# Routed rows scattered to expert regions group by group, and each slot of the expert stage fetched as contiguous rows

### What is the reference?

```python
x = x + attention(layernorm(x), wq, wk, wv)               # 16 heads, rotary positions
x = x + gated_cross_attention(layernorm(x), ctx, ctx)     # 8 heads, decay matrix, norm per head
z = layernorm(x)                                          # 2048 tokens x 128
top1 = argmax(z @ gate_W + gate_b, axis=-1)
for e in range(8):                                        # W1[e] 128 x 512, W2[e] 512 x 128
    mask = (top1 == e)[:, None]
    h = gelu((z * mask) @ W1[e] + b1[e])
    out += (h @ W2[e] + b2[e]) * mask
return x + out
```

### What was edited?

Rows no longer go to DRAM in token order. Each expert has a region of 2048 + 128 rows in `sorted_rows`, and a row now has 257 numbers: normalised row, residual row, token number. VectorE writes normalised rows straight into `srow`. `route` keeps running counts; three small matmuls (`ranks`) and three VectorE operations (`place`) give each row of a group its address, and GpSimd scatters the group's four tiles by four indirect DMAs (`scatter`). Once the totals are known, SyncE writes 128 zero rows behind the last row of each expert, at addresses that it loads from SBUF, and then fetches each slot with one plain DMA of 128 contiguous rows at a loaded address. The lists of tokens by small matmuls and the 23 indirect gathers are gone; the 23 output scatters stay, with their token numbers taken from the fetched rows. The ring of fetched rows is seven deep. Some loops over groups and all loops over slots are written out.

```diff
-ROW = 2 * D
+ROW = 2 * D + 1
+REGION = TOK + P
...
+    put("later", -1.0 * (r[:, None] >= col))
...
+        frow = yn_t_all[:, 0:ROWS_HELD * ROW].rearrange("p (s c) -> p s c", s=ROWS_HELD)
...
-            with sp.Fori(0, PAIRS) as p:
-                sp.wait_ge(rows_copied, p + 1)
-                sp.dma_start(normed_rows.rearrange("(t p) c -> p t c", p=P)[:, bass.ds(2 * p, 2)],
-                             srow[:, bass.ds(2 * p, 2)]).then_inc(rows_out, 16)
+            sp.wait_ge(zeros_set, 4)
+            sp.wait_ge(zero_at_ready, 1)
+            for e in range(E):
+                at = sp.value_load(zero_at[0:1, e:e + 1], min_val=0, max_val=E * REGION - P)
+                sp.dma_start(sorted_rows[bass.ds(at, P), :], zeros[:]).then_inc(zeros_out, 16)
+            sp.wait_ge(slot_at_ready, 1)
+            sp.wait_ge(rows_out, 16 * TILES)
+            sp.wait_ge(zeros_out, 16 * E)
+            for i in range(SLOTS):
+                s = i % ROWS_HELD
+                at = sp.value_load(slot_at[0:1, i:i + 1], min_val=0, max_val=E * REGION - P)
+                reach(sp, y_ready, i - ROWS_HELD + 1)
+                sp.dma_start(frow[:, s], sorted_rows[bass.ds(at, P), :]).then_inc(frow_in[s], 16)
...
+            def scatter(g):
+                pool.wait_ge(numbers_set, 1)
+                pool.wait_ge(dest_ready, g + 1)
+                if g < GROUPS - 1:
+                    pool.wait_ge(x2_ready, 2 * g + 2)
+                else:
+                    pool.wait_ge(x2_late, 1)
+                    pool.wait_ge(x2_ready, PAIRS - 1)
+                for t in range(g * G, g * G + G):
+                    pool.indirect_dma_start(sorted_rows, bass.IndirectOffsetOnAxis(ap=dest[:, t:t + 1], axis=0),
+                                            srow[:, t], None, bounds_check=E * REGION - 1,
+                                            oob_is_err=False).then_inc(rows_out, 16)
...
             pair(PAIRS - 1, 1, last=True)
+            scatter(0)
             add_heads(PAIRS - 1, 1, PAIRS, PAIRS - 1)
-            def gather(i, s):
-                pool.wait_ge(tile_token_set, i + 1)
-                apart(pool, pool_tick)
-                pool.indirect_dma_start(frow[:, s], None, normed_rows, bass.IndirectOffsetOnAxis(ap=tile_token[:, s:s + 1], axis=0),
...
                 pool.wait_ge(y_ready, i + 1)
-                apart(pool, pool_tick)
                 pool.indirect_dma_start(out_rows, bass.IndirectOffsetOnAxis(ap=tile_token[:, s:s + 1], axis=0),
                                         f_out[:, s, :], None, bounds_check=TOK - 1,
                                         oob_is_err=False).then_inc(out_done[s], 16)
-            nc.gpsimd.memset(frow[:], 0.0).then_inc(zeros_set, 1)
-            pool.wait_ge(zeros_set, 4)
-            pool.wait_ge(in_tile_ready, 1)
-            nc.gpsimd.tensor_tensor(number_in_tile[:, 1], in_tile[:], const("number_low").unsqueeze(2).to_broadcast([P, TILES, SLOTS]),
-                                    ALU.mult).then_inc(low_ready, 1)
-            for t in range(TILES - POOL_ROWS, TILES):
-                nc.gpsimd.tensor_scalar(in_row[:, t], nth_row[:], pos_row[:, t:t + 1], None, ALU.is_equal).then_inc(last_rows_ready, 1)
-            pool.wait_ge(rows_out, 16 * PAIRS)
-            for i in range(AHEAD):
-                gather(i, i)
-            with pool.Fori(0, ROUNDS) as k:
-                for s in range(RING):
-                    store(k * RING + s, s)
-                    gather(k * RING + s + AHEAD, (s + AHEAD) % RING)
-            for i in range(ROUNDS * RING, SLOTS):
+            for i in range(SLOTS):
                 store(i, i % RING)
...
-                copy(srow[:, bass.ds(2 * p, 2), 0:D], zn[:, pp]).then_inc(rows_copied, 1)
...
-                V.tensor_tensor(onehot[:, bass.ds(G * g, G), :], low, l_idx[:].unsqueeze(2).to_broadcast([P, G, E]),
-                                ALU.is_equal).then_inc(routed, 1)
+                k = vl.add(V.tensor_tensor(onehot[:, g % 2].rearrange("p e t -> p t e"), low, l_idx[:].unsqueeze(2).to_broadcast([P, G, E]),
+                                           ALU.is_equal))
+                vl.wait(dve, g, k)
+                V.tensor_tensor_scan(so_far[:, g % 2].rearrange("p e t -> p (e t)"), const("reset"),
+                                     onehot[:, g % 2].rearrange("p e t -> p (e t)"), 0.0, ALU.mult, ALU.add).then_inc(counted, 1)
+                V.tensor_scalar(region[:], l_idx[:], float(REGION), float(E * REGION), ALU.mult, ALU.add).then_inc(routed, 1)
                 vl.end()
+                if g < GROUPS - 1:
+                    dve.wait_ge(counted, g + 1)
+                    V.tensor_tensor(carried[:, (g + 1) % 2], carried[:, g % 2], so_far[:, g % 2, :, G - 1:G].to_broadcast([P, E, G]),
+                                    ALU.add).then_inc(carried_ready, 1)
+            def place(g):
+                dve.wait_ge(ranked, g + 1)
+                dve.wait_ge(routed, g + 1)
+                rank = rank_b[g][:, rank_at:rank_at + G * E].rearrange("p (e t) -> p t e", e=E)
+                step(V.tensor_tensor(mine[:], rank, onehot[:, g % 2].rearrange("p e t -> p t e"), ALU.mult))
+                step(V.tensor_reduce(rank_of[:], mine[:], X, ALU.add))
+                V.tensor_tensor(dest[:, g * G:g * G + G], rank_of[:], region[:], ALU.add).then_inc(dest_ready, 1)
...
+                    if t == 0 and there(g - 3):
+                        place(g - 3)
...
+            place(GROUPS - 3)
             route(GROUPS - 2)
+            place(GROUPS - 2)
             route(GROUPS - 1, source=last_logit_b)
-            def step(ins):
-                dve.wait_ge(vec_r, vr.add(ins))
-            dve.wait_ge(ranked, 1)
...
+            dve.wait_ge(totalled, 1)
+            count = total_b[:, 0:E]
+            vr.add(V.tensor_tensor(full[:], count.unsqueeze(2).to_broadcast([P, E, TILES]),
+                                   const("thr").unsqueeze(1).to_broadcast([P, E, TILES]), ALU.is_gt))
+            V.tensor_tensor(zero_at[:], count, const("e_region"), ALU.add).then_inc(zero_at_ready, 1)
+            dve.wait_ge(vec_r, vr.n)
             step(V.tensor_reduce(n_tiles[:], full[:], X, ALU.add))
             step(V.tensor_tensor_scan(end_tile[:], const("ones")[:, 0:E], n_tiles[:], 0.0, ALU.mult, ALU.add))
...
+            vr.add(V.tensor_tensor(start_tile[:], end_tile[:], n_tiles[:], ALU.subtract))
+            step(V.tensor_tensor(past, const("nth").unsqueeze(2).to_broadcast([P, SLOTS, E]),
+                                 end_tile[:].unsqueeze(1).to_broadcast([P, SLOTS, E]), ALU.is_ge))
+            vr.add(V.tensor_reduce(e_of[:], past, X, ALU.add))
+            vr.add(V.scalar_tensor_tensor(from_row[:], start_tile[:], -float(P), const("e_region"), ALU.mult, ALU.add))
+            step(V.scalar_tensor_tensor(rows_left[:], start_tile[:], float(P), count, ALU.mult, ALU.add))
+            step(V.tensor_tensor(its, const("e_high").unsqueeze(1).to_broadcast([P, SLOTS, E]),
+                                 e_of[:].unsqueeze(2).to_broadcast([P, SLOTS, E]), ALU.is_equal))
+            step(V.tensor_tensor(past, its, from_row[:].unsqueeze(1).to_broadcast([P, SLOTS, E]), ALU.mult))
+            step(V.tensor_reduce(slot_sum[:, 0], past, X, ALU.add))
+            step(V.scalar_tensor_tensor(slot_sum[:, 1], const("nth"), float(P), slot_sum[:, 0], ALU.mult, ALU.add))
+            V.scalar_tensor_tensor(slot_at[:], e_of[:], float(E), slot_sum[:, 1], ALU.is_lt, ALU.mult).then_inc(slot_at_ready, 1)
+            V.tensor_scalar(e_of_i[:], e_of[:], float(E - 1), None, ALU.min).then_inc(e_ready, 1)
+            step(V.tensor_tensor(its, its, rows_left[:].unsqueeze(1).to_broadcast([P, SLOTS, E]), ALU.mult))
+            dve.wait_ge(slot_at_ready, 1)
+            step(V.tensor_reduce(slot_sum[:, 1], its, X, ALU.add))
+            step(V.scalar_tensor_tensor(slot_sum[:, 0], const("nth"), -float(P), slot_sum[:, 1], ALU.mult, ALU.add))
+            step(V.tensor_scalar(valid[:], slot_sum[:, 0], const("row"), None, ALU.is_gt))
+            V.tensor_scalar(nobody[:], valid[:], -float(NOBODY), float(NOBODY), ALU.mult, ALU.add).then_inc(valid_ready, 1)
+            dve.wait_ge(valid_ready, 1)
...
+            def ranks(g):
+                to = rank_b[g][:, rank_at:rank_at + G * E]
+                flat = lambda a: a[:, g % 2].rearrange("p e t -> p (e t)")
+                pe.wait_ge(carried_ready, g + 1)
+                if g == 0:
+                    pe.wait_ge(routed, 1)
+                reach(pe, dest_ready, g - 1)
+                mm(to, ones_bf[:], flat(carried), stop=False)
+                pe.wait_ge(routed, g + 1)
+                mm(to, later_bf[:], flat(onehot), start=False, stop=False)
+                pe.wait_ge(counted, g + 1)
+                mm(to, ones_bf[:], flat(so_far), start=False).then_inc(ranked, 1)
+            def totals():
+                g = GROUPS - 1
+                to = total_b[:, 0:E]
```

(165 more changed lines are left out.)

93 lines of the change are left out of this document (22 added, 71 removed).

### Where does the old version spend its time?

One profiled execution on the slowest core, in us unless ns is written; L12 is line 12 of the kernel. 1 busy time (PEld: TensorE's weight loads), 2 busy tenths in 40 slices (PEclk: granted clock), 3 DMA queues, 4 the chain that ended last, 5 costly groups with the idle time before them and its releaser, 6 DMA issues.

```text
span 280.5 us, 6436 instructions
## 1 busy us (share of the span) xinstructions
PE 225.3 (80%) x1961; PEld 184.5 (66%) x1962; DVE 180.3 (64%) x512; ACT 147.9 (53%) x380; POOL 156.1 (56%) x151
## 2 busy tenths in 40 slices
PE   0869997899999999979998988825335998989971
PEld 0446775588878888767876876713224987878860
DVE  2769999997899778875547789888581122222210
ACT  1204737842454245944878879533104776667640
POOL 2259947059415930582246787743057477777752
PEclk9997999997999799997999999965555899999997
DMA  6499700100010001000000111111202122211000
GB/s 223 125 197 332 220 1 2 41 1 2 1 37 0 0 0 40 2 0 0 2 1 4 37 40 37 41 39 37 75 0 83 44 66 62 63 57 50 22 16 0
DMA packets 16830, 14.03 MB, mean 50 GB/s; under 512 B 7005, under 2 KB 13844, under 8 KB 16804
## 3 DMA queue, kind: packets, MB, share of 16 engines
q1 hardware_dynamic: 14964, 10.55, 13.3%
q0 software_dynamic: 1840, 3.16, 3.8%
HBM read 11.46 MB, written 3.60 MB: 54 GB/s over the span
## 4 chain that ended last, share of the span: by engine, by line
PE 40%; DVE 21%; issue 12%; DMA 11%; ACT 8%; POOL 5%; POOLq 1%; SPq 1%; DVEq 0%; ACTq 0%
PE bank L1355 33%; DMA out<-v_blk,tile_token 6%; DMA k_slot<-normed_rows,tile_token 3%; PE bank L1415 3%; DVE smax L969 2%; ACT qx_slot L611 2%; DVE prob L973 2%; DMA w_in<-in_L_attn_wv_w 2%; DVE xn L1156 2%; ACT prob L748 1%; POOL out L583 1%; DVE d_lhs L1189 1%; ACT d_rhs L610 1%; ACT kx_half L610 1%; POOL rot L420 1%
## 5 line engine op out<-in xcount | busy, mean ns | idle before, releaser
L1355 PE MATMUL bank<-k_slot,q_part 128*128 128x256 f32 x128 | 38.0, 425 | 3.2 <-DVE k_slot L1095 2.7
L619 ACT ACTIVATE prob<-prob 128x512 f32<-128x512 f32 x32 | 20.2, 630 | 31.3 <-DVE prob L973 31.0
L829 ACT ACTIVATE prob<-bank,b_t 128x128 f32<-128x128 f32 x92 | 26.3, 367 | 10.6 <-PE bank L1355 10.5
L583 POOL DMA_INDIRECT out<-v_blk,tile_token x23 | 23.2, 1008 | 13.0 <-DVE tile_token L1314 5.7
L576 POOL DMA_INDIRECT k_slot<-normed_rows,tile_token x23 | 23.7, 1032 | 8.6 <-issue 5.8
L1355 PEld LDWEIGHTS bank<-k_slot,q_part 128*128 128x128 f32 x128 | 23.7, 205 | 7.0 <-issue 4.4
L1324 DVE TENSOR_TENSOR v_blk<-bank,k_slot 128x128 f32<-128x128 f32 x23 | 6.7, 292 | 33.3 <-PE bank L1355 33.3
L610 ACT ACTIVATE prob_t<-bank 128x512 f32<-128x512 f32 x32 | 17.8, 594 | 19.5 <-PE bank L1415 19.3
L1355 PEld LDWEIGHTS bank<-v_blk,prob_t 128*64 128x64 f32 x512 | 21.9, 137 | 5.6 <-issue 4.4
L1355 PE MATMUL bank<-w_sb,prob 128*128 x184 | 24.9, 280 | 0.5 <-ACT prob L829 0.5
L969 DVE TENSOR_REDUCE smax<-bank 128x8 f32<-128x512 f32 x32 | 21.9, 685 | 5.2 <-PE bank L1355 5.1
(11 more groups left out here) (187 smaller groups left out, 508.3 us busy)
## 6 DMA issues: line engine op xcount, KB each, us to landing
w_sb<-in_L_ffn_W SPq DMA_DIRECT2D x1, 2048.0 KB, 10.5
normed_rows<-srow SPq DMA_DIRECT2D x8, 256.0 KB, 2.2
ctx_tok<-in_ctx SPq DMA_DIRECT2D x4, 256.0 KB, 2.7
ctx_v<-in_ctx SPq DMA_DIRECT2D x2, 512.0 KB, 7.5
xall<-in_x SPq DMA_DIRECT2D x1, 768.0 KB, 6.0
cst<-constants SPq DMA_DIRECT2D x1, 692.5 KB, 5.5
k_slot<-normed_rows,tile_token POOLq DMA_INDIRECT x23, 2.8
out<-v_blk,tile_token POOLq DMA_INDIRECT x23, 2.3
```

Of the source, the lines that this page charges most:

```text
L583: pool.indirect_dma_start(out_rows, bass.IndirectOffsetOnAxis(ap=tile_token[:, s:s + 1], axis=0), f_out[:, s, :], None, bounds_check=TOK - ...
L619: nc.scalar.activation(prob[:, i % 4], prob[:, i % 4], ACT.Exp, scale=HD ** -0.5).then_inc(exped, 1)
L829: o = nc.scalar.activation(f_hid[:, s, f], bank[s % 2][:, f], ACT.Gelu, bias=b1_t[:, bass.ds(e * FC + c, 1)])
L1355: mm = lambda o, a, b, start=True, stop=True: T.matmul(o, a, b, start=start, stop=stop, skip_group_check=True)
```

### How long did it take before?

| | before |
| --- | --- |
| median of 3 runs | 277.62 us (277.53 to 278.99) |
| the profiled execution, span | 280.5 us |
| busy over the span | PE 225.3, PEld 184.5, DVE 180.3, ACT 147.9, POOL 156.1 us |
| last one-hot rows end, first slot's transpose starts | 199.82 us, 212.97 us |
| last residual sum on VectorE starts | 272.46 us |
| `normed_rows` store, issue to landing | 2.2 us |
| indirect gather, scatter of a slot, issue to landing | 2.8 us, 2.3 us |
| expert numbers written, first ScalarE copy of weights that they choose | 210.46 us, 211.46 us |

### Did it help?

The kernel now needs 2.5% more time.

The changed kernel takes 284.76 us (284.43 to 285.22) against 277.57 us: a ratio of 1.0251, interval 1.021 to 1.0292, or 7.2 us slower. The forecast was 278.6 us, at most 284.5.

A forecast was written before the change was run, and what follows sets the result against it. GpSimd's indirect DMAs were taken to bound the slots before and TensorE after; +8 us between router and first slot and -7 in the slots gave about +1, so 278.6 us, between 273.5 and 284.5.

The forecast's parts named there:

- The sum is +8 at the turn and -7 in the slots: Whole kernel: 8 us added from router to first slot, 7 us saved in the 23 slots, about +1 us.
- the turn: The stretch from the router to the first slot, where the change was said to add 8 us.
- VectorE's work only, 1 to 2 us: Router to first slot: added operations of `route` and `place` on VectorE's chain cost 1 to 2 us more.
- Four scatters ahead of the last heads' sum: Before the routing: GpSimd's group 0 scatters cost 5.2 us, so VectorE's statistics come some 4 us later.
- Twelve scatters and eight zero writes: Behind the last routing: scatters land near 217, zeros near 218, first transpose at 220 to 222 instead of 213.
- Without gathers TensorE bounds the slots: The 23 slots: 2.2 us each instead of GpSimd's 2.6, some 52 us in all, saving about 7 us.
- The 59.5 us taken for the stage before: Slots of the kernel before: some 59.5 us from the first transpose to the last residual sum.
- The strongest way to the other side: Short address loads, faster scatters, slots at 2.2 us: the turn costs only 4 us, time 274 us; faster had chance 0.35.

### Why was the prediction wrong?

The chip's answer is +7.2 us. The main cause is that the moved work was put in front of other work in the streams of engines that were on the path there, so that this other work waited behind it. Three waits did it: TensorE stood 3.6 us in front of group 0's rank matmuls, VectorE 4.9 us behind group 0's four scatters on GpSimd, and the fetches waited for eight zero writes behind address loads on SyncE. With these three moved and all else kept, the kernel took 277.29 us, a ratio of 0.9967 (0.9878 to 1.0056) to the kernel before, against 1.0251 with them. (Its zero rows go to fixed addresses, which serves only inputs with 128 to 512 tokens for each expert.) Not every loss was gone then. By the traces the stages ahead of the first slot were still 6.1 us longer than before, 2.8 of them between the last logits and the first transpose, where twelve scatters stand in a queue; the slots and the end gave back 7.1 us.

- *"The sum is +8 at the turn and -7 in the slots."* The step that failed is what this sum leaves out: it gives cross-attention nothing. There, three rank matmuls stood in TensorE's stream ahead of the next tiles' matmuls, and TensorE waited there 3.62 us until VectorE had routed the group. The stretch between the last two operations of GpSimd that write `h_scale` in cross-attention grew from 7.23 to 10.88 us, or to 9.95 where the clock was full. With the ranks put before the last group's third tile and not its first it was 7.60 us, and the kernel took 282.3 us and not 284.8, though 0.8 us came back in the next stretch. The forecast had costed `route` and `place` as VectorE's work only, 1 to 2 us (the last group's routing did take 1.1 us longer), and never asked who waits for it. In the stages of two traces of like clock (the kernel before with two added setup operations, and the changed kernel), 3.6 us in cross-attention where nothing had been said, 9.4 and not 8 at the turn, 6.1 and not 7 given back in the slots and the end, and 0.3 ahead of all this make up the 6.2 us between the forecast and the result.
- *Four scatters ahead of the last heads' sum delay the statistics by some 4 us.* Right: the stretch that ends with the root of the last variances grew by 4.1 us. With the scatters behind that sum it was 3.7 us shorter again, and the kernel took 281.9 us.
- *Twelve scatters and eight zero writes, both ending near 215 to 218, put the first transpose at 220 to 222 instead of 213.* Right as a mechanism, slightly too small: scatters ended at 215.93, the zeros landed at 219.42, and the transpose came at 222.29. The whole turn cost 9.4 us (4.1, 1.1 and 4.2), where 8 had been said. The zero writes had been taken at 1 us each, which no row showed; they took 1.22. With zero writes to fixed addresses during attention the kernel took 283.7 us, and the stretch from the last logits to the first transpose lost 1.6 of its 4.2 us, so the larger part is left with the queue of scatters and the fetch behind it. Each scatter took GpSimd 1.28 us, start to start. The Trainium skill, "DMA: Bandwidth & Descriptors", section "SWDGE vs HWDGE vs iDMA", says that for such a DMA a GpSimd core computes the descriptors in software; the trace agrees: GpSimd was busy for 0.97 us or more with each indirect DMA, where the issue of a plain one took SyncE about 0.35 us.
- *Without gathers TensorE bounds the slots, and 7 us are saved.* Right in kind: slots came every 2.2 us once the clock was full, and the stage took 55.1 us where 52 had been said; its first slots ran at a granted clock of 0.54. The gain was 5.4 us in the slots and 0.7 at the end, in the traces of like clock. The 59.5 us taken for the stage before ended at the last but one residual sum, at 272.46 us, which the table of the kernel before calls the last; the last starts at 274.25.
- *The strongest way to the other side, short address loads and scatters issued faster than gathers.* It did not happen: SyncE needed 1.22 us for each load and write (206.56 to 216.34 for eight), and scatters started every 1.28 us where gathers had started every 1.31.

Not foreseen either, but small: two setup operations of VectorE lost 3.5 to 4 us beside memsets of GpSimd, where the kernel before lost 2.1 us on another, and put alone into the kernel before they cost about 1 us (ratio 1.0035, 1.0004 to 1.0065). With them two steps later the changed kernel took 287.1 us and gained nothing, at a mean granted clock of 0.897 to 0.906 where the changed kernel had 0.910 to 0.917; why it was lower stays open. Writing the loops out cost nothing (0.9986, 0.9938 to 1.0034). What set the clock's short falls, which differ from execution to execution, stays open.

### What carries over to other kernels?

When work is moved earlier to hide it, look at each engine's stream where it lands: an instruction that waits for a slower engine holds up what stands behind it, however short it is itself, as three matmuls of 0.2 us did here for 3.6 us. Put it behind the next work that is ready, and keep a run of indirect DMAs behind the operation that others wait for. A sum for such a change needs one line for each engine and stage that gets new instructions, with who waits there, and not only for the stage that the change is about.

### What did the runs show of the hardware?

- A VectorE copy of 128 x 16 and a scaling of 128 x 32 elements, started at 27.7 us while GpSimd cleared a tile from 26.8, ended at 31.7 when its three memsets did. The same copy took 0.78 us when it was put behind them. The Trainium skill, "SBUF — State Buffer", section "SBUF: two separate sides", says that VectorE in a two-port mode and GpSimd lock a port pair for whole instructions and the loser blocks; by that rule, the trace agrees: VectorE's operations ended with the memsets. Which mode the copy ran in, no run shows.
- Such a stall of 3.5 us, put into the kernel before, cost only 1 us in time: it took the place of a stall of 2.1 us on a later operation. Yet in the kernel before VectorE was busy for 9.0 to 9.8 us of every 10 from 20 to 60 us.
- Stages of the same work differ with the granted clock: the last but one operation that writes `h_scale` came at 171.43 us in the kernel before with 0.83 to 0.85 in four stretches of 10 us, and at 167.34 us with 0.84 in one, though with two more setup operations. Of these 4.1 us, 1.2 were there when attention's first reduction started (21.30 and 20.08 us). A difference of a per cent between two single traces can be clock and start alone.
